# A graph network on one core: the inverse root in two-tensor operations, a re-staged network turn, and 31 groups gathered ahead

## The edit

- `AHEAD` goes from 25 to 31 groups, so 248 gathers instead of 200 are issued before the first scatter, and 144 instead of 192 between the scatters.
- `inv_std` computes the same inverse root of variance plus epsilon in 11 operations: one on a tensor and two scalars (the first guess on the bit pattern), ten on two tensors, of which three add a constant that is read from a column of `poly` by a broadcast. The division by 64 and a constant factor move into `gain_r`, which ScalarE's tanh uses as its scale. Epsilon comes from a 65th column of `z_sq`, set once to 64 times epsilon, which the row sums take along; ScalarE writes the other 64. For the first layer an operation on scalars adds it.
- In the network stage the first layer's squares, row sums and root get tiles of their own (`blk`, `m_first`), and are done in the turn before. The products, transposes, sums and scales at the turn's boundary are put in another order.
- In the first stage VectorE's work is cut into halves and quarters, and the row sums of block m+2 come between the quarters of block m.

```diff
-AHEAD = 25
+AHEAD = 31
...
-STEPS = 2 * LAYERS
 MAGIC = float(0x5F3759DF)
+POLY = (-5.0 / 3.0, 20.0 / 9.0, -64.0 / 3.0)
+ROOT_SCALE = -8.0 * 0.375 / (64.0 / 3.0 - 64.0 / 9.0)
+SQ = GC * (D + 1)
...
             at[0] += n * width
-        for name in ("x_0", "x_1", "y_in", "z_sq", "z_nrm", "h_t"):
+        for name in ("x_0", "x_1", "y_in", "z_nrm", "h_t"):
             carve(name, 2, BW)
...
-            def inv_std(st, done):
-                total, var, t, y = (st[:, k, :] for k in range(4))
-                def scaled(o, i_, m, c):
-                    return g.tensor_scalar(out=o, in0=i_, scalar1=m, scalar2=c, op0=ALU.mult, op1=ALU.add)
+            def inv_std(st, done, first):
+                total, z, t, y = (st[:, k, :] for k in range(4))
+                def plus(o, x_, k):
+                    return g.tensor_tensor(out=o, in0=x_, in1=poly[:, k:k + 1].to_broadcast([128, Q * GC]), op=ALU.add)
                 def times(o, x_, y_):
                     return g.tensor_tensor(out=o, in0=x_, in1=y_, op=ALU.mult)
-                def held(ins):
-                    step(ins)
+                if first:
+                    step(g.tensor_scalar(out=total, in0=total, scalar1=1.0, scalar2=D * EPS, op0=ALU.mult, op1=ALU.add))
                     pool.sem_inc(S["pool_passed"], 1)
-                held(scaled(var, total, 1.0 / D, EPS))
-                step(scaled(y.bitcast(I32), var.bitcast(I32), -0.5, MAGIC))
+                step(g.tensor_scalar(out=y.bitcast(I32), in0=total.bitcast(I32), scalar1=-0.5, scalar2=MAGIC,
+                                     op0=ALU.mult, op1=ALU.add))
                 step(times(t, y, y))
-                held(times(t, t, var))
-                step(scaled(total, t, 0.375, -1.25))
-                held(times(total, total, t))
-                step(g.tensor_scalar(out=total, in0=total, scalar1=1.875, scalar2=1.0, op0=ALU.add, op1=ALU.mult))
-                step(times(y, y, total))
-                step(times(t, y, y))
-                held(times(t, t, var))
-                step(scaled(t, t, -0.5, 1.5))
-                times(y, y, t).then_inc(done, 1)
+                step(times(t, t, total))
+                step(plus(t, t, 0))
+                step(times(t, t, t))
+                step(plus(t, t, 1))
+                step(times(z, y, t))
+                step(times(t, z, z))
+                step(times(t, t, total))
+                step(plus(t, t, 2))
+                times(y, z, t).then_inc(done, 1)
+            def layer_root(u, l, j):
+                if exists(j, u):
+                    waits((S[f"m_zss{u}"], inner(l, j, Q - 1)))
+                    inv_std(m_stat[:, u, :, :], S[f"m_rstd{u}"], False)
+            def first_root(u, j):
+                if exists(j, u):
+                    waits((S[f"m_fss{u}"], Q * j + Q))
+                    inv_std(m_first[:, u, :, :], S[f"m_frs{u}"], True)
             def m_turn(j, jp):
                 step.begin(j)
-                for k in range(STEPS):
-                    if unit(k, j):
-                        u, l, jb = unit(k, j)
-                        waits((S[f"m_zss{u}"], nth(l, jb, Q - 1)),)
-                        inv_std(m_stat[:, u, :, :], S[f"m_rstd{u}"])
+                if isinstance(j, int) and j == 0:
+                    first_root(0, 0)
+                    first_root(1, 0)
+                for l in (1, 2):
+                    for u in range(2):
+                        layer_root(u, l, j)
+                for u in range(2):
+                    first_root(u, j + 1)
+                    layer_root(u, 3, j)
             by_pairs(pool, TURNS, m_turn, ahead=3)
             step.phase()
...
                 if m + 1 < NB:
-                    p_front(m + 1)
-                p_back(m)
+                    x_means(m + 1)
+                for h in range(2):
+                    if m + 1 < NB:
+                        centre(m + 1, h)
+                    square_sums(m, h)
+                inv_stds(m)
+                for q in range(Q):
+                    normalise(m, q)
+                    if m + 2 < NB:
+                        x_sums(m + 2, q)
...
+            def row_sums(u, l, j, q):
+                if exists(j, u):
+                    dve.wait_ge(S[f"m_zsq{u}"], inner(l, j, q))
+                    v.tensor_reduce(out=m_stat[:, u, 0, q * GC:(q + 1) * GC],
+                                    in_=z_sq[u][:, q * SQ:(q + 1) * SQ].rearrange("p (c d) -> p c d", d=D + 1),
+                                    axis=AX.X, op=ALU.add)\
+                        .then_inc(S[f"m_zss{u}"], 1)
...
+            def first_sums(u, j):
+                if exists(j, u):
+                    for q in range(Q):
+                        dve.wait_ge(S[f"m_fsq{u}"], Q * j + q + 1)
+                        v.tensor_reduce(out=m_first[:, u, 0, q * GC:(q + 1) * GC],
+                                        in_=cols(blk[u][:, q * W:(q + 1) * W]), axis=AX.X, op=ALU.add)\
+                            .then_inc(S[f"m_fss{u}"], 1)
...
             def scale(u, l, j, q):
-                dve.wait_ge(S[f"m_rstd{u}"], LAYERS * j + l + 1)
-                wait(dve, S[f"m_zt{u}"], nth(l, j, q) - Q)
-                z = y_in[u][:, q * W:(q + 1) * W] if l == 0 else psum[4 * u + q][:, :]
-                v.tensor_tensor(out=cols(z_nrm[u][:, q * W:(q + 1) * W]), in0=cols(z),
-                                in1=b8(m_stat[:, u, 3, q * GC:(q + 1) * GC]), op=ALU.mult)\
-                    .then_inc(S[f"m_zn{u}"], 1)
+                if exists(j, u):
+                    if l:
+                        dve.wait_ge(S[f"m_rstd{u}"], (LAYERS - 1) * j + l)
+                    else:
+                        dve.wait_ge(S[f"m_frs{u}"], j + 1)
+                    wait(dve, S[f"m_zt{u}"], nth(l, j, q) - Q)
+                    z = psum[4 * u + q][:, :] if l else y_in[u][:, q * W:(q + 1) * W]
+                    stat = m_stat if l else m_first
+                    v.tensor_tensor(out=cols(z_nrm[u][:, q * W:(q + 1) * W]), in0=cols(z),
+                                    in1=b8(stat[:, u, 3, q * GC:(q + 1) * GC]), op=ALU.mult)\
+                        .then_inc(S[f"m_zn{u}"], 1)
...
             def m_turn(j, jp):
-                for k in range(STEPS):
-                    u, l, _ = due(k, j)
-                    this, before = unit(k, j), unit(k - 1, j)
+                for q in range(Q):
+                    scale(0, 0, j, q)
+                    add_input(0, j - 1, 1 - jp, q)
+                for q in range(Q):
+                    scale(1, 3, j - 1, q)
+                for q in range(Q):
+                    row_sums(0, 1, j, q)
+                    scale(1, 0, j, q)
+                for q in range(Q):
+                    add_input(1, j - 1, 1 - jp, q)
+                for l in (1, 2):
                     for q in range(Q):
...
+                        row_sums(1, l, j, q)
+                        scale(0, l, j, q)
+                    if l == 2:
+                        first_sums(0, j + 1)
+                    for q in range(Q):
+                        row_sums(0, l + 1, j, q)
+                        scale(1, l, j, q)
+                first_sums(1, j + 1)
+                for q in range(Q):
+                    row_sums(1, 3, j, q)
+                    scale(0, 3, j, q)
+            step.begin(0)
+            for u in range(2):
+                step(v.memset(z_sq[u].rearrange("p (c d) -> p c d", d=D + 1)[:, :, D:D + 1], D * EPS))
+            dve.wait_ge(S["loads_g"], 16 * 4 * LAYERS)
+            v.tensor_scalar(out=gain_r[:, :], in0=gain[:, :], scalar1=ROOT_SCALE, scalar2=None, op0=ALU.mult)\
+                .then_inc(S["gain_ready"], 1)
+            for u in range(2):
+                first_sums(u, 0)
+            step.phase()
             by_pairs(dve, TURNS, m_turn, ahead=3)
             step.phase()
...
+            def squares(u, l, j):
+                if exists(j, u):
+                    for q in range(Q):
+                        act.wait_ge(S[f"m_z{u}"], inner(l, j, q))
+                        wait(act, S[f"m_zss{u}"], inner(l, j, q) - Q)
+                        a.activation(z_sq[u][:, q * SQ:(q + 1) * SQ].rearrange("p (c d) -> p c d", d=D + 1)[:, :, 0:D],
+                                     cols(psum[4 * u + q][:, :]), ACT.Square)\
+                            .then_inc(S[f"m_zsq{u}"], 1)
...
+            def first_squares(u, j):
+                if exists(j, u):
+                    act.wait_ge(S[f"m_y{u}"], 16 * j + final(j, u))
+                    for q in range(Q):
+                        wait(act, S[f"m_fss{u}"], Q * (j - 1) + q + 1)
+                        a.activation(blk[u][:, q * W:(q + 1) * W], y_in[u][:, q * W:(q + 1) * W], ACT.Square)\
+                            .then_inc(S[f"m_fsq{u}"], 1)
...
+                tanhs(0, 0, j)
+                tanhs(1, 3, j - 1)
+                squares(0, 1, j)
+                tanhs(1, 0, j)
+                for l in (1, 2):
+                    squares(1, l, j)
```

(170 more changed lines are left out.)

## The program it belongs to

```python
h = jnp.maximum(_layernorm(x), 0.0)
mi = segment_sum(ew * h[start], end);  mo = segment_sum(ew * h[end], start)
h = jnp.concatenate([mi, mo, h], axis=1)
for W, b, g, be in ((W1, b1, g1, be1), ..., (W4, b4, g4, be4)):   # 192x64, then 64x64 three times
    h = jnp.tanh(_layer_norm(h @ W + b, g, be))                   # (z - mean) * rsqrt(var + 1e-5) * g + be
x = x + h
# two graph convolutions on the edges with batch norms follow; out = x + their result
```

## Baseline

| | before |
|---|---|
| median of 3 runs | 4416.93 us (4400.78 to 4417.94) |
| profiled execution | 4409.59 us, span 4407.5 us |
| granted TensorE clock, mean | 0.745 |
| busy over the span: PE, DVE, ACT, POOL | 66%, 66%, 34%, 64% |
| 0 to 400 us (first stage, gathers): DVE, POOL busy | 355.18, 279.12 us |
| 470 to 800 us (message stage), 330 us: DVE, POOL busy; POOL instructions | 218.94, 271.80 us; 192 |
| 1600 to 1800 us (network stage), 200 us: PE, DVE, ACT, POOL busy; clock | 171.74, 137.45, 125.24, 73.93 us; 0.97 |

### Its profile

The page is one execution under the profiler, slowest core; times in us unless marked ns, Lnnn a source line. Parts: engine busy times, 40 slices in busy tenths (PEclk is TensorE's granted clock), DMA queues, the critical chain, the costliest instruction groups (busy, mean ns, idle before and its releaser), DMA issues. The chain is left out here.

```text
span 4407.5 us, 51435 instructions
## 1 busy us (share of the span) xinstructions
PE 2912.8 (66%) x14356; PEld 1956.0 (44%) x14356; DVE 2891.9 (66%) x5737; ACT 1509.5 (34%) x2642; POOL 2838.6 (64%) x3177
## 2 busy tenths in 40 slices
PE   5785444444444888888755565555678877876788
PEld 4562222222222666667644444444544444443622
DVE  8988766666663766766645555444277777777477
ACT  4551111111112666666533333333234444343200
POOL 7756888888885333333367777777678888877100
PEclk8887667677766999999965555555777777777877
DMA  4542222222224434434212222222634444454699
GB/s 171 194 169 18 19 19 19 19 19 19 19 19 121 151 143 179 174 127 171 121 34 36 36 38 36 36 36 36 241 116 131 126 130 127 118 168 140 245 403 394
DMA packets 237998, 497.65 MB, mean 113 GB/s; under 512 B 146096, under 2 KB 146608, under 8 KB 204848
## 3 DMA queue, kind: packets, MB, share of 16 engines
q1 hardware_dynamic: 86536, 431.71, 25.7%
q0 software_dynamic: 150528, 64.35, 13.6%
q10 hardware_dynamic: 808, 0.17, 0.0%
HBM read 302.23 MB, written 193.83 MB: 113 GB/s over the span
## 5 line engine op out<-in xcount | busy, mean ns | idle before, releaser
L648 POOL DMA_INDIRECT agg_tab<-v_buf,to_i x392 | 660.7, 1685 | 158.0 <-issue 135.0
L564 POOL DMA_INDIRECT y_tab<-v_buf,to_i x392 | 635.7, 1622 | 183.6 <-issue 126.2
L1325 PE MATMUL bank<-blk,e_buf 128*64 128x512 f32 x784 | 288.4, 900 | 533.3 <-DVE e_buf L811 533.3
L1081 ACT ACTIVATE v_buf<-bank 128x256 f32<-128x256 f32 (+1 forms) x296 | 134.1, 455 | 1107.9 <-DMA agg_tab<-v_buf,to_i 382.7
L558 POOL DMA_INDIRECT area<-in_x,end_i x392 | 435.4, 1111 | 120.3 <-issue 108.2
L641 POOL DMA_INDIRECT area<-agg_tab,end_i x392 | 421.2, 1074 | 121.4 <-issue 112.6
L641 POOL DMA_INDIRECT area<-x_tab,end_i x392 | 384.1, 980 | 130.2 <-issue 105.7
L829 DVE TENSOR_REDUCE m_stat<-area 128x8 f32<-128x512 f32 x400 | 266.1, 681 | 295.7 <-ACT area L1149 286.7
L1287 PE MATMUL bank<-ident,area 128*128 128x128 f32 x2000 | 291.4, 297 | 187.2 <-DVE area L836 187.1
L1325 PEld LDWEIGHTS bank<-blk,e_buf 128*64 128x64 f32 x784 | 87.0, 203 | 699.4 <-issue 640.5
L599 POOL TENSOR_SCALAR m_stat<-m_stat 128x32 f32<-128x32 f32 (+1 forms) x400 | 95.7, 239 | 467.9 <-DVE m_stat L829 399.3
(11 more groups left out here) (210 smaller groups left out, 6354.5 us busy)
## 6 DMA issues: line engine op xcount, KB each, us to landing
agg_tab<-wide SPq DMA_DIRECT2D x52, 992.0 KB, 12.2
area<-y_tab SPq DMA_DIRECT2D x48, 1024.0 KB, 7.7
y_tab<-wide SPq DMA_DIRECT2D x24, 1024.0 KB, 4.1
area<-in_x SPq DMA_DIRECT2D x24, 1024.0 KB, 8.2
x_tab<-area SPq DMA_DIRECT2D x24, 1024.0 KB, 4.3
blk<-x_tab SPq DMA_DIRECT2D x48, 512.0 KB, 3.6
blk<-agg_tab SPq DMA_DIRECT2D x48, 512.0 KB
y_tab<-wide SPq DMA_DIRECT2D x48, 512.0 KB, 2.8
```

The lines of the kernel that those rows point to most:

```text
L564: g.indirect_dma_start(out=y_tab[:, :], out_offset=bass.IndirectOffsetOnAxis(ap=to_i[:, e, t:t + 1], axis=0), in_=vals[:, t // GT % 2, t % ...
L648: g.indirect_dma_start(out=agg_tab[i][:, :], out_offset=bass.IndirectOffsetOnAxis(ap=to_i[:, 0, t:t + 1], axis=0), in_=vals[:, (i * EG + t ...
L1325: last = t_.matmul(psum[2 + h][e * D:(e + 1) * D, 0:4 * P], hw[:, b, 2 * h + k, 1 - e, :], a_same[h][:, 2 * e + k, :], start=k == 0, stop= ...
```

## Forecast, written ahead of the run

GpSimd was taken to bound the kernel through the message stage, and its root the network stage, with TensorE as floor there. 4417 - 50 (message stage) - 108 (network stage) = 4259 us; predicted 4260 us, range 4210 to 4315 us.

## Measured

The kernel now needs 0.96% less time.

The changed kernel takes 4367.95 us in the median of 4 runs (4363.53 to 4374.97), and the kernel before, with one more run, 4412.82 us. The ratio is 0.9904, with a 95% interval of 0.9878 to 0.9929: faster by about 1%, where 4260 us was forecast. The profiled execution has a span of 4366.0 us, against 4407.5 us.

The account below looks back on a forecast made before the run.

Parts of the forecast that it names:

- the 108 forecast: Network stage: 8.3 us less in each of about 13 turns, 108 us in all.
- In the network stage the root is in the loop.: Network stage: GpSimd's 4.2 us inverse root was taken as part of the loop that repeats every 8.28 us.
- 11 two-tensor operations take about 3.3 us, 0.9 us less.: Network stage, GpSimd: the new inverse root was to take about 3.3 us, 0.9 us less than before.
- The first layer's roots leave the path.: Network stage, turn's boundary: first-layer roots would no longer delay the steps, three of which took 23.35 us; no separate gain given.
- TensorE as the floor, 55.6 us a turn.: Network stage: TensorE, busy 171.74 of 200 us, was to limit a turn to no less than 55.6 us.
- The estimate of 56.5 us: Network stage: expected length of one turn after the change, down 8.3 us from 64.8 us.
- GpSimd's work is only moved, so the stage ends about 50 us earlier.: Up to the message stage's end: 48 gathers (67 us) moved ahead fill GpSimd's 50.0 us idle time, saving about 50 us.
- VectorE's finer work: First stage: VectorE's work in smaller pieces was to run under the gathers and add nothing.
- The range: Whole kernel: 4210 to 4315 us around the forecast of 4260 us.
- The slow case: Network stage: engines waiting at the boundary lengthen a turn to 71 us (+78), time 4445 us; slower by over 0.5%: 0.03.
- The convolution stages stay as they are.: Convolution stages: no change in time was expected.

## Looking back

### Why the prediction was wrong

The direction was right and the size was not: 4260 us was forecast, outside its range of 4210 to 4315 us, and 4368 us measured. The main cause is that the network stage gave 40 us of the 108 forecast, since GpSimd's root did not set its step: with a root of 3.46 us instead of 4.2 a plain step took 8.29 us, as before (8.28). The second is that the first stage became 31 us longer, which was forecast to change nothing. The first cause is enough by itself: with the first stage nearly back at its old pace the kernel took 4351.9 us, still outside the range.

**"In the network stage the root is in the loop."** This step failed. It was read from the scale that waited 0.33 us for the root, and from roots that followed each other every 8.28 us. A step is the time from one root to the next, and a turn, the eight or six steps in which one block of each stream goes through its layers. The loop that set it went from the last quarter's product over its square, its row sum, the scale behind that sum in VectorE's order and the transposes to the next products: 4.07 us, and three more products at 1.40 us make 8.29 us. With the shorter root the step stayed at 8.29 us. With the old 12-operation root put back into the changed kernel it was 8.29 us as well, and the network stage took 809.5 us instead of 805.4. With VectorE's last scale taken ahead of the last sum, and the root as it was, the stage fell to 783.7 us. A wait of VectorE for GpSimd at the start of a step is made up for before its end, because VectorE takes 1.20 us for the sum and the scale of a quarter and TensorE 1.40 us for a quarter's product. The margin was small: the loop over the old root, its 4.28 us to the first scale, five operations at 0.60 us and 0.89 us to the next root, comes to an estimate of 8.17 us, and with the scale ahead of the sum, which puts one operation more into it, the loop over the new root did set the step, at 8.05 us. The Trainium skill, in "Perfetto Trace Analysis", section "Optimization Strategy", says to look for the gaps on the engine that one optimises and for the instruction that ends them. The trace agrees: on TensorE, the busiest engine there, the gap of a plain step (0.70 us) is ended by VectorE's scale, not by the root.

**"11 two-tensor operations take about 3.3 us, 0.9 us less."** Held nearly: the root lasts 3.46 us, from 1848.33 to 1851.79 us, where it was 4.2. It was simply not on the path.

**"The first layer's roots leave the path."** In the timeline they did, though narrowly: one of them ends at 1865.62 us, and VectorE's last sum, for which the next root waits, at 1865.76 us. But their squares and sums were moved, not removed: the two steps that took them in grew from 8.29 to 9.34 us. The old boundary of three steps and one plain step took 31.6 us, and the two steps that are left of them take 26.95 us. Together a turn gains 2.6 us. No run took this part of the change back alone, and the clock may have a share in it, which was not measured apart: before, TensorE's granted clock fell to the lower level (1.2 GHz) for 3.4 us once a turn, behind a wait of TensorE of 2.74 us at the boundary, and in the changed kernel it did not. Eleven whole turns of the stage took 719.8 us before and 683.5 us after, which is 36 of the 40 us. Five of these come from a single turn of the kernel before, which took 70.1 us and in which the clock was at the lower level for 13.7 us.

**TensorE as the floor, 55.6 us a turn.** It was never reached, as TensorE was busy for 178.17 of 200 us, or 55.4 us a turn, while the turn took 62.2 us. A floor from one engine's busy time says how far the time can fall, not how far it will. The estimate of 56.5 us had put the turn next to it without following one quarter through the engines.

**"GpSimd's work is only moved, so the stage ends about 50 us earlier."** Two things were missed. First, up to the first scatter the pace was not GpSimd's but that of the first stage, for whose values it stood idle for 50.0 us. There, VectorE's finer work was said to add nothing, without a look at where the loads land. With the row sums of the block after the next put between the quarters of the current one, VectorE waits 1.15 us for a load issued 5.1 us before, and the quarters, their transposes and the next load come later: a block took 13.66 us instead of 11.97, and the first scatter went at 382.2 us instead of 351.5. TensorE's granted clock fell as well, from 0.84 to 0.75 in the mean between 100 and 280 us, and what it cost by itself was not measured. With the sums taken behind the quarters the blocks took 12.14 us at a clock of 0.80, the first scatter went at 358.1 us, and the kernel took 4351.9 us. With the gathers set back to 25 groups the first scatter stayed at 382.7 us, so the gathers had no part in it.

Second, 48 gathers fewer in the message stage at 1.34 us each (mean between 480 and 1280 us before) would be 64 us, and it fell by 38.6 us. So even with the first stage repaired the last scatter came 32.5 us earlier than before, at 1344.0 us, and not 50. Scatters wait longer than before: 122.8 us ahead of 316 of them in these 800 us, against 92.6 us ahead of 304. At the old 0.305 us each that would be 96.4 us, so 26 us in 800 are new waits, and for 17.4 us of the 122.8 the scatters waited for values of ScalarE. GpSimd alone no longer sets the pace there. Which operation of the message stage sets that was not tried.

**The range.** It allowed for a network stage that gains less, but not for a gain of little more than a third of the forecast, and not for a loss in a stage that was taken as neutral. The slow case that was named, a turn grown to 71 us by waits at the boundary, did not come; the turn shrank.

**"The convolution stages stay as they are."** Their code did; their time moved a little, see below.

### What to carry to other kernels

A wait that ends on an engine is not proof that the engine sets the pace: follow one piece of work once around, back to the same instruction of the next step, and see whether the waiting engine has caught up by then. In kernels with fixed program orders, the order of two operations on one engine can be worth more than a shorter operation on another: VectorE's last scale ahead of its last sum took 21.7 us off the stage, and 0.7 us off each root 4 us. Before an operation on a prefetched buffer is moved forward, compare its new place with the time at which the load is issued and lands, and see what frees the buffer of the next load: here it was freed by transposes of the very quarters that now had to wait.

### What the runs showed of the hardware

GpSimd's small operations stretch while VectorE works on two operands in SBUF. The root of the changed kernel at 1813.08 us is one that runs beside VectorE's scales of the first layer, whose inputs are both in SBUF, where the other scales read one from PSUM. The timeline shows the scale, GpSimd's pair and its group of three:

```profile
1813.38 1.13 POOL L596 TENSOR_TENSOR m_stat<-m_stat 128x32 f32<-128x32 f32 x2
1813.40 0.68 DVE L884 TENSOR_TENSOR area<-area,m_first 128x512 f32<-128x512 f32 x1
...
1815.54 1.78 POOL L596 TENSOR_TENSOR m_stat<-m_stat 128x32 f32<-128x32 f32 x3
```

In the first-layer root at 1861.76 us, beside which VectorE runs scales from PSUM and row sums without a gap, the same pair takes 0.57 us and the same three 0.91 us. The root at 1813.08 lasts 5.4 us, to 1818.5, instead of 3.46. It costs no time there, as the scale that needs it stands behind other work of VectorE until 1818.93. The Trainium skill, in "GPSIMD Engine Reference", section "Key points", says that GpSimd shares its SBUF interfaces with VectorE and meets contention with instructions that have two SBUF inputs; the trace agrees with it here.

On GpSimd a broadcast operand costs nothing here: in the undisturbed root at 1848.33 us an addition of a constant from `poly` takes 0.24 us, and a single multiplication of two full tensors 0.24 to 0.25 us. In the mean of all inner roots the additions took 240 ns (225 of them) and the multiplications 293 ns, the stretched ones included. A row sum over 520 elements took 691 ns (300 of them), and one over 512 before took 681 ns (400): the 65th column costs about 10 ns an operation.

The stages behind the network stage, whose code is the same in all six kernels, took between 2174.3 us (before) and 2187.3 us (sums behind the quarters) in the profiled executions. The first stage, the same in the changed kernel and in three of the runs, let the first scatter go at 382.2 to 387.7 us. Differences of a few microseconds between kernels are therefore not explained by the stages that were edited.
